# The product of the edge attributes with their weights: two matmuls of 32 bits in place of six rounded ones

## The edit

The rows of e go to TensorE as they were loaded, in 32 bits, against weights in 32 bits. Two matmuls per tile stand where six stood. ScalarE's cast and VectorE's subtraction for e, their buffers and their two semaphores go, the weights of e are loaded straight into their place, and the rows of e have three buffers instead of two.

```diff
-        w_e = [sb(f"w_e{i}", [P, KC, D], F32R) for i in range(2)]
+        w_e = sb("w_e", [P, KC, D])
-        eT = [sb(f"eT{h}", [P, 2 * KC * P]) for h in range(2)]
-        e_part = [[sb(f"e_part{i}{h}", [P, 2, KC, P], F32R) for h in range(2)] for i in range(2)]
+        eT = [sb(f"eT{h}", [P, 2, KC, P]) for h in range(3)]
...
-        raw_weights = ((w_s, 0, w_y[:]), (w_kv, 0, w_raw[:, :, 0]), (w_kv, D, w_raw[:, :, 1]),
-                       (w_e, 0, w_raw[:, :, 3]))
+        raw_weights = ((w_s, 0, w_y[:]), (w_kv, 0, w_raw[:, :, 0]), (w_kv, D, w_raw[:, :, 1]))
...
             def load_e(m):
                 if m * 2 < TILES:
-                    over(sp, e_low, m - 1)
-                    sp.dma_start(eT[m % 2][:], et[m]).then_inc(e_in[m % 2], 16)
+                    over(sp, kv_mm, 2 * m - 4)
+                    sp.dma_start(eT[m % 3][:].rearrange("p j c e -> p (j c e)"), et[m]).then_inc(e_in[m % 3], 16)
...
-            def high_e(m):
-                if m * 2 >= TILES:
-                    return
-                act.wait_ge(e_in[m % 2], (m // 2 + 1) * 16)
-                over(act, kv_mm, (m - 1) * 2)
-                nc.scalar.copy(e_part[0][m % 2][:].rearrange("p j c e -> p (j c e)"), eT[m % 2][:]).then_inc(e_high, 1)
...
-            def low_e(m):
-                if m * 2 >= TILES:
-                    return
-                dve.wait_ge(e_high, m + 1)
-                nc.vector.tensor_tensor(e_part[1][m % 2][:].rearrange("p j c e -> p (j c e)"), eT[m % 2][:],
-                                        e_part[0][m % 2][:].rearrange("p j c e -> p (j c e)").bitcast(F32),
-                                        ALU.subtract).then_inc(e_low, 1)
...
                 product(kv_b[t % 2][:], [a[:, t % 2, :] for a in sd], w_kv, True, False)
-                pe.wait_ge(e_low, t // 2 + 1)
-                product(kv_b[t % 2][:, 0:D], [a[t // 2 % 2][:, t % 2].rearrange("p c e -> p (c e)") for a in e_part],
-                        w_e, False, True).then_inc(kv_mm, 1)
+                m = t // 2
+                pe.wait_ge(e_in[m % 3], (m // 3 + 1) * 16)
+                for c in range(KC):
+                    ins = nc.tensor.matmul(kv_b[t % 2][:, 0:D], eT[m % 3][:, t % 2, c, :], w_e[:, c, :],
+                                           start=False, stop=(c == KC - 1))
+                ins.then_inc(kv_mm, 1)
```

More of the change, by code:

```diff
@@ L219, in build @@
         dst_in = [sem(f"dst_in{p}") for p in range(2)]
-        e_in = [sem(f"e_in{h}") for h in range(2)]
+        e_in = [sem(f"e_in{h}") for h in range(3)]
         gathered = [sem(f"gathered{r}") for r in range(RIN)]
@@ L227, in build @@
         low_ready = sem("low_ready")
-        e_high = sem("e_high")
-        e_low = sem("e_low")
         kv_mm = sem("kv_mm")
@@ L376, in load_rest @@
                     load_weights(2, wq)
-                    load_weights(3, we)
+                    sp.dma_start(w_e[:], we.rearrange("(c k) n -> k c n", k=P)).then_inc(loaded_w, 16)
                 if n == 2:
@@ L707, in edge_slot @@
                 square_z(s - LAG - 1)
-                if s % 2 == 0:
-                    high_e(s // 2 + 1)
                 high_mv(s - 7)
@@ L1079, in edge_slot @@
                 compare(s)
-                if s % 2:
-                    low_e((s + 1) // 2)
                 take_z(s - LAG)
```

## The computation

```python
# x: (50000, 256) nodes, src, dst: (25000,) edges sorted by dst, edge_attr: (25000, 256); H = 8 heads of C = 32
q = (x @ Wq + bq).reshape(n, H, C)
k = (x @ Wk + bk).reshape(n, H, C)
v = (x @ Wv + bv).reshape(n, H, C)
e = (edge_attr @ We).reshape(-1, H, C)
kj = k[src] + e
alpha = jnp.einsum('ehc,ehc->eh', q[dst], kj) / jnp.sqrt(jnp.float32(C))
# softmax of alpha over the edges of one dst
msg = (v[src] + e) * alpha[:, :, None]
out = jax.ops.segment_sum(msg, dst, num_segments=n).reshape(n, H * C) + (x @ Ws + bs)
result = layernorm(x + out)
```

## Baseline

| | before |
|---|---|
| median of 3 runs | 1257.13 us (1255.24 to 1258.63) |
| profiled execution, its own time | 1258.83 us |
| its span in the profile | 1257.0 us |
| mean granted TensorE clock | 0.983 |
| TensorE, matmuls (PE) | busy 1211.9 us, 96% |
| TensorE, weight loads (PEld) | busy 1100.4 us, 88% |
| VectorE (DVE) | busy 1071.4 us, 85% |
| ScalarE (ACT) | busy 748.1 us, 60% |
| GpSimd (POOL) | busy 855.5 us, 68% |
| L1158, the six matmuls with w_e, all tiles | 1176 instructions, busy 170.3 us |
| L1138, the node projection | 1568 instructions, busy 372.2 us |

### One profiled run, no edit

One profiled execution on the slowest core, in us unless ns is written; L12 is line 12 of the kernel. 1 busy time (PEld: TensorE's weight loads), 2 busy tenths in 40 slices (PEclk: granted clock), 3 DMA queues, 4 the chain that ended last, 5 costly groups with the idle time before them and its releaser, 6 DMA issues. The chain is left out here.

```text
span 1257.0 us, 26960 instructions
## 1 busy us (share of the span) xinstructions
PE 1211.9 (96%) x7651; PEld 1100.4 (88%) x7651; DVE 1071.4 (85%) x3333; ACT 748.1 (60%) x2263; POOL 855.5 (68%) x748
## 2 busy tenths in 40 slices
PE   7799999999999999999999999999999999999983
PEld 6588888888888888889999999999999899999872
DVE  4788888787778878899999999999999999999973
ACT  2544455555555555566666666666766666666651
POOL 1566656566656656556877878777787677887854
PEclk9899999999999999999999999999999999999986
DMA  5899878878888887753344434444434344444311
GB/s 200 281 299 318 315 268 287 281 267 276 276 273 283 274 269 273 264 185 94 118 118 132 139 117 137 137 130 150 135 128 144 125 140 137 146 134 130 115 55 40
DMA packets 106715, 238.57 MB, mean 190 GB/s; under 512 B 24597, under 2 KB 39113, under 8 KB 106568
## 3 DMA queue, kind: packets, MB, share of 16 engines
q1 hardware_dynamic: 78152, 167.50, 39.5%
q0 software_dynamic: 28416, 69.35, 17.8%
HBM read 156.05 MB, written 88.78 MB: 195 GB/s over the span
## 5 line engine op out<-in xcount | busy, mean ns | idle before, releaser
L533 POOL DMA_INDIRECT rows_in<-xrows_dram,slot x308 | 371.3, 1206 | 85.3 <-issue 82.4
L1138 PE MATMUL bank<-w_y,xT 128*128 128x256 f32 x1568 | 372.2, 383 | 16.6 <-DVEq L753 8.3
L1138 PEld LDWEIGHTS bank<-w_y,xT 128*128 128x128 f32 x1568 | 288.0, 192 | 51.5 <-issue 8.4
L1158 PE MATMUL bank<-w_kv,sd 128*128 128x512 f32 x1176 | 311.1, 400 | 0.0
L561 POOL DMA_INDIRECT out_dram<-area,where x196 | 217.5, 1110 | 64.8 <-issue 55.7
L627 ACT ACTIVATE square<-y 128x256 f32<-128x256 f32 x392 | 159.8, 409 | 167.8 <-DVE var L834 108.6
L1158 PEld LDWEIGHTS bank<-w_kv,sd 128*128 128x128 f32 x1176 | 211.4, 189 | 35.7
L637 ACT CAST sd<-bank 128x512 fp32r<-128x512 f32 x196 | 115.2, 588 | 159.5 <-PE bank L1150 159.5
L1158 PE MATMUL bank<-w_s,sd 128*128 128x256 f32 x1176 | 192.6, 299 | 0.4 <-DVE area L983 0.4
L524 POOL TENSOR_TENSOR rstd<-var,half 128x4 f32<-128x4 f32 x98 | 116.2, 1186 | 110.7 <-DVE var L834 109.2
L826 DVE TENSOR_TENSOR y<-bank,bias_s 128x512 f32<-128x512 f32 x196 | 134.1, 684 | 64.5 <-PE bank L1138 64.1
(11 more groups left out here) (123 smaller groups left out, 1750.5 us busy)
## 6 DMA issues: line engine op xcount, KB each, us to landing
xT<-xt_dram SPq DMA_DIRECT2D x98, 512.0 KB, 4.3
out_dram<-y SPq DMA_DIRECT2D x98, 512.0 KB, 4.0
eT<-et_dram SPq DMA_DIRECT2D x98, 256.0 KB, 2.7
dst_all<-dst_row_dram SPq DMA_DIRECT2D x49, 256.0 KB
ahead<-rows_in SPq DMA_DIRECT2D x42, 256.0 KB, 4.4
rows_in<-ahead SPq DMA_DIRECT2D x84, 128.0 KB
rows_in<-xrows_dram,slot POOLq DMA_INDIRECT x392, 3.6
out_dram<-area,where POOLq DMA_INDIRECT x196
```

The lines of the kernel that those rows point to most:

```text
L533: nc.gpsimd.indirect_dma_start(out=rows_in[:, t % RIN, i, :], out_offset=None, in_=xrows, in_offset=bass.IndirectOffsetOnAxis(ap=slot[:, t ...
L1138: ins = nc.tensor.matmul(node_bank(p)[:, i * D:(i + 1) * D], xT[:, u % RX, c, 2 * b + i, :], w_y[:, c, :], start=(c == 0), stop=(c == KC - 1))
L1158: ins = nc.tensor.matmul(to, rows[a][:, c * P:(c + 1) * P], weights[b][:, c, :], start=(first and n == 0), stop=(last and n == len(terms) ...
```

## Timing with the edit

The kernel now needs 2.1% more time.

| | before | after |
|---|---|---|
| median | 1255.88 us (8 runs, 1254.55 to 1258.63) | 1281.83 us (8 runs, 1281.20 to 1283.57) |
| ratio | 1 | 1.0207, 95% interval 1.0196 to 1.0218 |
| profiled execution, its span | 1258.83, 1257.0 us | 1282.03, 1280.1 us |
| PE, PEld busy | 1211.9, 1100.4 us | 1237.0, 1108.8 us |
| DVE, ACT, POOL busy | 1071.4, 748.1, 855.5 us | 1017.5, 701.4, 792.1 us |

The kernel is slower by 26 us: 2.1%, though it has 392 fewer matmul records (7259 instead of 7651), and all three other compute engines are less busy. The profiled execution of the kernel before, 1258.83 us, was longer than any of its eight timed runs, so the two spans differ by 23.1 us and not by 26.

The account below looks back on a forecast made before the run. The prediction took TensorE to bound the kernel where the change acts. It summed 1257 + 30 (32-bit matmuls) - 2 (start and VectorE's holds) = 1285 us, with a range of 1273 to 1292 us.

Parts of the forecast that it names:

- TensorE bounds the kernel: Edge part, 600 to 900 us: TensorE busy for all of 300 us, so its time for e counts, 196 times.
- Two 32-bit matmuls take longer than six rounded ones: TensorE's product with e: 0.86 us against 0.71, longer by 0.15 to 0.16 us per tile, about 30 us over 196.
- The relief of VectorE and ScalarE, and the start: Unsplit weights of e at the start, and places where VectorE now and then holds TensorE up: 2 us back.
- called about as long as VectorE's subtraction: Work removed for e: ScalarE's cast taken as about as long as VectorE's subtraction, 678 ns for two tiles.
- The other side: Edge loop: VectorE, 93% busy, paces it through hidden short stalls; losing 0.34 us per tile gives about 1245 us; faster: 0.06.

## Review

### Why the prediction was right

**TensorE bounds the kernel, so its time for the product with e goes into the end one to one.** Right. TensorE was busy for 300 of 300 us in the middle of the edge part before and after. With six rounded matmuls kept and the work of VectorE and ScalarE on the parts taken away, VectorE fell from 279.7 to 262.2 us in that stretch and the late tiles kept their 4.19 and 4.30 us from one to the next. The other way round, with the 32-bit matmuls kept and issued twice, the late tiles grew by 0.86 us.

**Two 32-bit matmuls take longer than six rounded ones, by 0.15 to 0.16 us a tile, about 30 us in all.** Right, and this is the main cause of the 26 us. A 32-bit matmul of 256 columns is two records of 0.216 us, so two make 0.86 us; six rounded ones at 0.118 us make 0.71 us. The cost of the form alone was measured twice: 30.2 us with VectorE's and ScalarE's work on the parts of e kept, 30.5 us without it, each uncertain by some 2 us. With two rounded matmuls per tile, the count of the change and the form of before, the kernel took 1180.54 us, 77 us less than before. So the number of matmuls is not what counts, but the time each of them holds TensorE. The price could be read in advance, because the node projection in the same kernel had the same shape and type as the new matmuls.

The Trainium skill, "FP8 and Floating Point Precision", section "TensorE Precision Notes", says that true FP32 takes four passes through the array, and that reduced precision reads FP32 and truncates it. By that rule a 32-bit matmul of 256 columns is an estimated 4 x 256 columns at 2.4 GHz, 0.43 us, if one column takes one cycle; the trace agrees, with 2 x 0.216 us at a granted clock of 1.00.

**The relief of VectorE and ScalarE, and the start, give back 2 us.** This is the term that was mis-sized. Taken alone, the relief and the new loads of e made the kernel 4.5 us faster (2.9 to 6.3 by the interval), and putting the work back beside the 32-bit matmuls cost 4.2 us. The step failed in looking for short waits "now and then" in the steady loop, where there are none to win. At the start 0.3 us are shown: TensorE's longest wait for VectorE there took 5.9 us in each of the three kernels that load the weights of e straight into place, and 6.3 us in the three that split them. The rest of the start scatters by more: the first edge tile came to its first product after 63.6, 64.8 and 65.7 us in the former, and after 64.2 to 64.8 us in the latter. That VectorE holds TensorE up in places was right. The largest single piece lies at one place, where VectorE puts 4.6 us of one-time work between two tiles. TensorE's idle there fell from 2.28 to 0.98 us, and the half clock for 3.4 us that followed the longer idle did not come after the shorter one. The two tiles got 2.9 us nearer to their usual length. The tile behind the last node pairs gave 0.7 us. At tiles 188 to 194 the kernel after is another 1.2 us nearer to the usual, because two waits for gathered rows are gone, but they are gone with VectorE's and ScalarE's work put back, too, so this is no relief. What else of the 4.2 to 4.5 us lies in the ends of the program or in the shift from one execution to the next is open.

The forecast was a change of 28 us, and 26.0 were measured: the term fell short by 2.2 to 2.5 us, and the cost came out 0.2 to 0.5 us over its 30. As a time, 1285 us was 3.2 us too long; the other 1.2 us come from the kernel before, with a median of 1255.88 us over eight runs where three had given 1257.13. ScalarE's cast was called about as long as VectorE's subtraction without a row for it; it takes 608 ns beside 678, and nothing hangs on it.

**The other side, VectorE as the hidden pace of the loop, for about 1245 us.** It was not. Had it been so, its relief alone would have brought the kernel to 1245 us or less; it brought 1253.35 us beside 1257.87. The price of this side was not worked out either: 0.34 us less in 196 tiles is 67 us, which against TensorE's 30 makes 1220 us. VectorE was at 93% and still had room in every tile but two or three. When TensorE lost 0.47 us per tile, with two rounded matmuls, the loop did begin to feel its neighbours: 15 of 92 us did not arrive, about 13 of them in tiles in which TensorE waited for gathered rows.

### What to carry to other kernels

Price a matmul by the time from one start to the next of the same form and shape in a dense stretch, never by how many there are: three rounded matmuls in place of one 32-bit matmul cost 0.35 us against 0.43 us here. When a form changes, add the group behind it to the sum, since part of its time can be recorded there. The relief of an engine that is not the pace paid here only where that engine held TensorE up, above all behind some one-time work; look there first, and look at the granted clock behind the stall, too.

### What the runs showed of the hardware

The switch between the rounded and the 32-bit form had no price of its own: four more records took 0.86 us beside 0.86 us for the first four. TensorE's records overlap so far that short idle times do not show in its busy share: a rounded matmul with w_e is recorded as 281 ns long, while the next one starts 118 ns later, so by an estimate from these two some 0.16 us can pass unseen. In the kernel before, recorded waits of 0.18 and 0.49 us made their two tiles 0.26 and 0.71 us longer. The Trainium skill, "Perfetto Trace Analysis", section "Identifying the Most-Contended Engine", warns that matmul busy time is no good measure of the distance to the roofline; these records agree. At the one-time work of VectorE, TensorE's idle of 2.28 us (kernel before) was followed by 3.4 us at a granted clock of 0.50, those of 1.82 us (32-bit matmuls with the work on the parts kept) and 1.31 us (six rounded matmuls without that work) by 0.50 too, and that of 0.98 us (the change) by no drop; each of these was followed by a second idle time of 0.40 us. The length of the idle time does not decide it alone: with two rounded matmuls per tile, an idle of 2.19 us in a wait for gathered rows was followed by a granted clock of 1.00. What else decides was not tested.
